# A transformer layer with two mixtures of experts on one core: a shorter routing, an opening loaded in order of need, and a new plan of beats

**Profile.** The page is one execution under the profiler, slowest core; times in us unless marked ns, Lnnn a source line. Parts: engine busy times, 40 slices in busy tenths (PEclk is TensorE's granted clock), DMA queues, the critical chain, the costliest instruction groups (busy, mean ns, idle before and its releaser), DMA issues.

```text
span 1205.4 us, 23434 instructions
## 1 busy us (share of the span) xinstructions
PE 1019.5 (85%) x8694; PEld 792.4 (66%) x8694; DVE 714.6 (59%) x2345; ACT 567.2 (47%) x1286; POOL 461.9 (38%) x720
## 2 busy tenths in 40 slices
PE   2789888788778778989888999997887898898998
PEld 1456655556555555777667788886765677777877
DVE  2566774867667585677676433256787548446241
ACT  1366767565574555643222333223332464554553
POOL 3344544657464564446543000023453532412010
PEclk9998988878796887999888999998998998998999
DMA  7343442222221120200000143120000142330321
GB/s 200 93 138 104 136 125 67 64 80 60 55 78 49 54 71 18 76 4 9 5 4 3 53 125 97 49 99 18 19 23 13 34 103 59 53 107 18 117 69 61
DMA packets 71570, 78.57 MB, mean 65 GB/s; under 512 B 8373, under 2 KB 63908, under 8 KB 71200
## 3 DMA queue, kind: packets, MB, share of 16 engines
q1 hardware_dynamic: 67360, 70.23, 20.5%
q0 software_dynamic: 4096, 6.84, 2.7%
HBM read 38.23 MB, written 11.68 MB: 41 GB/s over the span
## 4 chain that ended last, share of the span: by engine, by line
PE 51%; DVE 21%; POOL 10%; ACT 7%; issue 7%; DMA 2%; SPq 2%; another core or an unknown queue 1%; DVEq 0%; POOLq 0%; ACTq 0%
PE pb L720 5%; PE pb L978 5%; PE pb L968 4%; DVE XB L1074 3%; PE pb L805 3%; PE pb L792 3%; PE pb L794 3%; DVE arena L1106 3%; PE pb L569 2%; POOL arena L1784 2%; PE pb L711 2%; PE pb L712 2%; PE pb L679 2%; PE pb L671 2%; DVE arena L1064 1%
## 5 line engine op out<-in xcount | busy, mean ns | idle before, releaser
L1106 DVE TENSOR_REDUCE arena<-pb 128x4 f32<-128x308 f32 (+1 forms) x256 | 137.0, 577 | 77.1 <-PE pb L536 68.2
L1558 ACT ACTIVATE arena<-pb 77x512 f32<-77x512 f32 (+1 forms) x256 | 139.0, 598 | 85.2 <-PE pb L552 80.3
L1613 ACT ACTIVATE arena<-pb 128x256 f32<-128x256 f32 x128 | 48.7, 385 | 162.4 <-PE pb L712 140.1
L1896 POOL DMA_INDIRECT arena<-yd,arena x64 | 64.3, 1005 | 142.6 <-issue 142.6
L1782 POOL TENSOR_SCALAR arena<-arena 128x4 f32<-128x4 f32 x64 | 12.5, 196 | 237.5 <-DVE arena L1067 235.3
L569 PE MATMUL pb<-arena 77*32 77x128 f32 (+1 forms) x2048 | 97.2, 313 | 3.1 <-ACT arena L1566 1.9
L711 PE MATMUL pb<-XLT,arena 128*128 128x256 f32 x256 | 81.2, 400 | 14.7 <-DVE arena L1259 14.7
L536 PEld LDWEIGHTS pb<-arena 64*128 64x128 bf16 x1024 | 31.0, 104 | 86.1 <-DVE arena L1106 36.1
L1838 POOL DMA_INDIRECT xd<-XB,arena x64 | 64.3, 1004 | 52.2 <-DVE arena L1227 34.7
L536 PE MATMUL pb<-arena 64*128 64x77 bf16 (+1 forms) x1024 | 51.9, 229 | 36.3 <-DVE arena L1106 21.1
L712 PE MATMUL pb<-XLT,arena 128*128 128x256 f32 x256 | 79.8, 395 | 0.0
(11 more groups left out here) (230 smaller groups left out, 2471.9 us busy)
## 6 DMA issues: line engine op xcount, KB each, us to landing
arena<-arena SPq DMA_DIRECT2D x190, 128.0 KB, 2.3
arena<-in_pe SPq DMA_DIRECT2D x32, 514.5 KB
arena<-in_pr SPq DMA_DIRECT2D x8, 768.0 KB, 4.9
arena<-arena SPq DMA_DIRECT2D x48, 77.0 KB
xd<-arena SPq DMA_DIRECT2D x8, 320.0 KB, 3.5
arena<-xd SPq DMA_DIRECT2D x8, 320.0 KB, 5.6
yd<-arena SPq DMA_DIRECT2D x8, 320.0 KB, 5.1
XO<-in_x SPq DMA_DIRECT2D x8, 256.0 KB, 3.5
```

What stands on the lines that cost most here:

```text
L1106: e.tensor_reduce(NM[i % 2][0][:, b, 4 * h:4 * h + 4, h2], bk[h2][:, 0:4 * nk].rearrange("p (t k) -> p t k", t=4), AX, ALU.max, negate=Tru ...
L1558: e.activation(PT[n % 2][0:nk, 512 * hf:512 * hf + 512], bk[2 + hf][0:nk, :], ACT.Exp, scale=SC8).then_inc(a_exp, 1)
L1896: e.indirect_dma_start(G[x % 8], None, yd, bass.IndirectOffsetOnAxis(ap=IDG.bitcast(U32)[:, k, b:b + 1], axis=0), bounds_check=None, oob_i ...
```

**Timings so far.**

- time, median of 3 runs: 1196.68 us (1196.06 to 1198.26)
- profiled execution: 1207.24 us, its span 1205.4 us
- opening, up to the first `s2`: 52.5 us
- beats 0 to 47 / 48 to 127 / 128 to 158: 133.7 / 340.8 / 145.0 us
- routed experts / slots: 108.0 / 425.4 us
- PE busy in the span: 1019.5 us (85%), mean granted clock 0.915 of full
- DVE, ACT, POOL busy: 714.6, 567.2, 461.9 us

**Reference program.**

```
x = x + L0_xattn(layernorm(x), ctx, mask)   # cross-attention over 77 keys, self-attention over 128,
                                            # FFN 128->512->128; 16 heads of 8; after each of the three:
                                            #   h = h@w + b + residual; (h-mu)*rsqrt(var+eps)*g + be
x = x + L0_ffn(layernorm(x))                # 8 experts, top-2 of a token, capacity 640 of 4096 tokens,
                                            # and a shared FFN: silu(x@sg) * (x@su) @ sd
x = x + L1_xattn(layernorm(x), ctx)         # cross-attention both ways, with a gate
x = x + L1_ffn(layernorm(x))                # 8 experts, each expert chooses 33 tokens of a sequence

# L0_ffn, the routing
xn      = x * rsqrt(mean(x*x) + eps);   logits = xn @ router_w.T;   probs = softmax(logits)
topk_p, topk_i = top_k(probs, 2);       rw = topk_p / sum(topk_p)
# a token's place in an expert's queue is the count of earlier tokens that chose this expert;
# places from 640 up are dropped
```

**Modification.**

1. **Routing.** `logits` multiplies by the token's scale while it reads PSUM. `choose` (9 DVE instructions) ranks as before and ends in a running sum of `SEL` over the four sequences with a carried start, `CUM` (one scan over 40 columns). `cum` adds two matmuls in PSUM, the count within the sequence and `ones` times `CUM`, so that the place in the expert's queue comes out whole. `margin` (4) takes the difference of the two chosen logits; ACT's exponential is taken of it [128x4] instead of [128x32]; `counts` (2), `places` (5) and `shares` (5) make indices and weights. DVE has 26 instructions for a group instead of 41.
2. **Plan of beats.** The last norm's steps, `t2`, `router` and the routing of a self unit move later and are spread over more beats; POOL's order within a beat is `ln_scale` and `square`, the affines, `rest_mid` and `rest`, bias adds, scatters; the bias add of the output projection moves from d = -6 to d = 4.
3. **Opening.** x of group 0, mask, constants, x of group 1, weights and half of the context come first, the other half at beat -12, the row vectors last. ACT issues the writes of the mask's parts (4 DMAs instead of 8 on SP) and unit 0's two middle key spreads. Unit 1 is prepared five beats earlier (`prep`). Units 0 and 1 use three PSUM banks for their preparation (`prep_banks`), and unit 0's `s1` alternates between banks 0/1 and 2/3 (`s1_bank`). The two matmuls that fold a bias move from beats -12 to -9 to beats 0 to 3.
4. The loop has one beat more (to 159), and three shared items move from the slots into it.

```diff
-BEAT0, BEAT1 = -24, NCH + 31
+BEAT0, BEAT1 = -24, NCH + 32
+def prep(i):
+    return 8 * i - (5 if i == 1 else 0)
+def prep_banks(i):
+    return (6, 7, 4) if i < 2 else (6, 6, 6)
+def s1_bank(m):
+    return 2 * (m % 2) if m < 8 else 0
+def count_beat(g):
+    return 35 if g < 3 else 33
...
             def cum(g):
-                e.matmul(bk[6][:, 0:32], CST[:, C_LT:C_LT + 128], f2(SEL), start=True, stop=True)
-                e.matmul(bk[6][:, 32:64], ones[:, :], f2(SEL), start=True, stop=True).then_inc(p_cum, 1)
+                c = bk[6][:, 0:32].rearrange("p (b e) -> p b e", b=GB)
+                e.matmul(c, CST[:, C_LT:C_LT + 128], SEL, start=True, stop=False)
+                e.matmul(c, ones[:, :], CUM[:, :, 0:GB].rearrange("p e b -> p b e"), start=False,
+                         stop=True).then_inc(p_cum, 1)
...
-                        if d == 31:
+                        if d == count_beat(g):
                             cum(g)
-                        if d == 27:
+                        if d == 28:
                             t2(g)
+                        if d == 29:
+                            router(g)
...
+                L.tick(e.tensor_tensor(SEL, RR[:, 0], RR[:, 1], ALU.add))
+                L.own_done()
+                e.tensor_tensor_scan(CUM.rearrange("p e b -> p (e b)"), CST[:, C_MK:C_MK + 40],
+                                     SELX.rearrange("p e b -> p (e b)"), 0.0, ALU.mult, ALU.add).then_inc(v_sel, 1)
...
                     if kind == "s":
+                        if d == (41 if g < 4 else 37):
+                            shares(g)
+                        if d == count_beat(g) + 2:
+                            places(g)
                         if d == 32:
-                            route2(g)
-                        if d == 29:
-                            route1(g)
+                            margin(g)
+                        if d == 31:
+                            choose(g)
...
-                        if d in (34, 35, 36, 37):
-                            if g < NG - 1:
-                                scatter(g, d - 34)
-                            elif d < 36:
-                                scatter(g, 2 * (d - 34))
-                                scatter(g, 2 * (d - 34) + 1)
+                        k = d - count_beat(g) - 3
+                        if g < 4 and d in (45, 47, 48, 49):
+                            scatter(g, (45, 47, 48, 49).index(d))
+                        if 4 <= g < NG - 1 and k in range(4):
+                            scatter(g, k)
+                        if g == NG - 1 and k in range(2):
+                            scatter(g, 2 * k)
+                            scatter(g, 2 * k + 1)
```

More of the change, by code:

```diff
@@ L1240, in route2 @@
-                L.own_done()
-                L.tick(e.reciprocal(den, den))
+                L.tick(e.tensor_scalar(w1_, DEN, 1.0, None, ALU.add))
                 L.tick(e.tensor_scalar(IDF, IDF, float(E1 * CAP1), None, ALU.is_lt))
                 L.own_done()
-                for k in range(2):
-                    L.tick(e.tensor_tensor(WT[:, k, gb], WT[:, k, gb], den, ALU.mult))
+                L.tick(e.reciprocal(w0, w1_))
+                L.own_done()
+                L.tick(e.tensor_tensor(w1_, DEN, w0, ALU.mult))
@@ L1267, in dve @@
                     d, (kind, g) = n - 8 * i, UNITS[i]
-                    if kind == "c" and d == -22:
+                    if kind == "c" and n == first(i):
                         L.wait_ge(d_x[g % 4], 16 * (g // 4 + 1))
@@ L1623, in act @@
                 for i in range(NU):
+                    if i < 2 and n - prep(i) == -14:
+                        middle(2 * i + 1, (g_rest, 4 * i + 2), 512)
+                        if i == 0:
+                            L.wait_ge(a_mid, 1)
+                            for s in (1, 4):
+                                e.dma_start(SETS[0][1][s:128:8, :, 0:GB * C], SF[0][2][:, 0:GB * C]) \
+                                    .then_inc(d_qk[0], 16)
+                    if i < 2 and n - prep(i) == -15:
+                        middle(2 * i, (g_rest, 4 * i + 1), GB * nkeys(i))
+                for i in range(NU):
                     d, (kind, g) = n - 8 * i, UNITS[i]
@@ L1850, in pool @@
                     if kind == "s":
-                        if d == 23:
+                        if d == 24:
                             ln_scale(LNF, 2 * g)
-                        if d == 26:
+                        if d == 27:
                             ln_scale(LNF, 2 * g + 1)
+                        if d == 28:
+                            square(g)
+                for i in range(NU):
+                    d, (kind, g) = n - 8 * i, UNITS[i]
+                    x2 = grp(XB, g)
                     if d == 14:
```

328 lines of the change are left out of this document (172 added, 156 removed).

**Forecast.** It took PE's waits to bound the kernel: the PE-DVE chain, and SP's DMA issuing in the opening. Terms -11 + 2 - 17 - 9 = -35 from 1196.7 gave 1162 us, range 1144 to 1183.

**Outcome.** The kernel now needs 3.5% less time.

The changed kernel takes 1152.12 us (median of 4 runs, 1151.59 to 1156.26) against 1196.37 before: a ratio of 0.965, 95% interval 0.9601 to 0.9698, 44 us less. Its profiled execution took 1151.73, close to its median; that of before was 10.6 above its own. So the two profiles differ by 55.5 us of span, about 11 more than the medians.

A forecast was written before the change was run, and what follows sets the result against it.

The forecast's parts named there:

- Opening, -11: Up to the first `s2`: fewer issues on SP and two bank pairs for `s1` start `s2` at 41.5, -11 us.
- beats 0 to 47: +2: Beats 0 to 47: four bias matmuls and a later mask-row spread add 2 us, bounds 0 to +6.
- Beats 48 to 127, -17: Five periods of self and cross units: changed routing and norms save 17 us, bounds -5 and -30.
- rival C: Beats 48 to 127: fewer waits, fewer clock falls, -15 us, total 1147; sign a clock over 0.93; chance 0.19.
- -10 to the second block: Beats 48 to 127: the second routing block, 6.4 us on DVE, becomes small pieces in different beats; -10 us.
- -6 to the norms: Beats 48 to 127: POOL's scale first and applies a beat apart from `t2` cut transposes' 7.2 us waits; -6 us.
- -1 to `choose`: Beats 48 to 127: `choose`, as long as before but one beat later, leaves `to`'s 15.0 us waits but for -1.
- Tail, -9: Beats 128 on: PE's idle time 22.2 to 8 us, -14, against +5 for lost cover; bounds -5 and -14.
- +5 at the first `tx`: End of the tail: the last group's scatters stand later, leaving their cover before the experts about 5 us short.
- B: Waits only move: POOL's `square` and bias add delay the cross norm's scale, `choose` the division; -18, 1179; chance 0.22.
- D: Tail, bound by PE: the clock stays at 1.2 GHz for 100 us more, +15, 1212; chance 0.05.
- E: No change: beats 0 to 47 take back the opening's gain, middle and tail at small bounds; 1195; chance 0.04.

The follow-up runs named there:

- e1: Kernel before with only the new opening and the loop's added beat with its three shared items; routing and POOL's order as before: 1192.38 us, ratio 0.9999.
- e4: Changed kernel with POOL's order within a beat as before; the bias add's beat stayed as changed: 1149.18 us, ratio 0.9642 to the kernel before.
- e8: Changed kernel with the loop ending one beat earlier, three shared items back in the slots: 1153.39 us, ratio 0.9684 to the kernel before.
- e9: Changed kernel timed once more, nothing edited: 1150.85 us, ratio 0.9645 to the kernel before.
- e10: Changed kernel with the bias fold's matmuls and evictions at beat -12, ahead of the first `s1`: 1152.63 us, ratio 0.9653 to the kernel before.
- e6: Changed kernel with unread matmuls added, 20 ahead of the first `s1` and 8 ahead of unit 1's: 1157.44 us, ratio 0.9692 to the kernel before.
- e5: Changed kernel with the last norm's steps, `t2`, router, logits and square at the old beats: 1145.16 us, ratio 0.9607 to the kernel before.
- e2: Kernel of e1 with the shortened routing at the old plan's beats: 1174.03 us, ratio 0.9844 to the kernel before.
- e11: Changed kernel with short routing in blocks at d = 30 and 33, scatters at 35 to 38, norms at new beats: 1178.76 us, ratio 0.9884 to the kernel before.

**Why the prediction was right, and where its terms were off.**

**Opening, -11: right in time of `s2`, worth nothing in the end.** `s1` came at 25.98 (27 forecast) in steps of 0.77 (0.9), unit 1's spreads let `s1` go on at 38.62 (37.4), `s2` at 42.1 (41.5). The step that failed is the next, **"beats 0 to 47: +2"**, with +6 as its bound; it measured +8.2, and 6.6 in e1 (139.3 against 132.7 between the first `s2` and the first instruction of beat 48), so that the opening as a whole is worth 0.9999. Waits make most of it: 17.3 us of PE became 23.0, and 23 to 26 in the profiles of e1, e4, e8, e9 and e10. I priced the four bias matmuls by PE's 0.48 each and did not ask who waits at them: DVE waits 2.0, 2.3 and 2.9 us for PE's half of the fold with the maxima behind it in its queue, and two `s1` wait 1.2 each for them. Nor did I count that `to` would wait 4 us more behind norms. The clock is the other part: unit 0 ran at 0.68 where it had 1.00. e6 did not keep the clock up in unit 0, and e10, which took the fold away, did not bring the time down, so the shares stay open. Of the section "Issuing engines are not separate DMA queues" of the Trainium skill's page "DMA: Bandwidth & Descriptors", by which moving issues to another engine saves only the time of issuing, one can only say that `s2` came 10.4 earlier, more than the 6.4 of issues saved, and that the end time shows neither.

**Beats 48 to 127, -17: the sum of the waits came out by luck, and the clock was left out.** From e1 to the changed kernel, between the first instructions of beats 48 and 128, the stage falls from 337.2 to 308.9 (184.0 to 492.9, PE busy 268.31). Waits fall from 56.3 to 40.6, by 15.7, against 17 forecast; PE's busy time falls from 280.88 to 268.31, by 12.6, for the same matmuls at 0.87 instead of 0.84. The second part is near the 15 that rival C gave to the clock, though C's sign, a clock over 0.93, is not there; and that fewer waits raise the clock is not shown, as e4 and e5 have more waits and a higher clock. At one place of the changed kernel a wait and a fall of the clock stand together (timeline, then windows):

```profile
294.15 0.48 PE L684 MATMUL pb<-CST,arena 128*128 128x128 f32 x1 [1.95 <-DVE arena L1185]
```

```profile
290.00:292.00 2.00, 2.00 (x44) 1.82 (x42) 1.40 (x5) 0.32 (x2) 1.67 (x5) 1.00 0.03 8
292.00:294.00 2.00, 0.20 (x8) 0.00 (x0) 1.77 (x8) 1.29 (x3) 1.32 (x2) 0.98 0.01 4
294.00:296.00 2.00, 1.85 (x15) 1.46 (x17) 1.29 (x4) 0.34 (x2) 1.69 (x3) 0.50 0.09 35
```

PE stands 1.95 us, and behind it goes on at the lower level. The split of the -17 was wrong. I gave -10 to the second block, -6 to the norms, -1 to `choose`; from e1 to the changed kernel `s1` for maxima falls by 5.4 (16.3 to 10.9), transposes for applies by 1.9 (7.2 to 5.3), and `to` by 8.6 (15.9 to 7.3). The corners show that shortening the routing gives about 18 us over the whole kernel (tail included), that its later beats give 27 to 29, and that the norms' move gives nothing or costs 5: with it PE's clock is lower than with the norms at their old beats (0.87 against 0.92). Why the clock is lower with fewer waits is not settled. That `choose` gains nothing at `to` by its later beat holds in the sum: with the norms at their old beats and `choose` at 29 and 31, `to` waits 18.0 and 18.3 (e2, e5). But they are not the same waits: in e2 four of 2.7 to 3.1 stand behind rank, margin and an apply, in e5 none is longer than 2.1 and none stands behind the rank. The second block before has 26 instructions, not 22; nothing hangs on it.

**Tail, -9: right by two errors.** PE's waits fell from 22.2 to 14.7 (136.30 - 121.56), by 7.5 and not by 14; the wait of the shared FFN's first products went from 14.7 to 1.3, better than the 6 forecast, but one transpose waits 4.7 and `ffn2` waits 4.2 for the logits, new. The +5 at the first `tx` did not come: 1.47 instead of 0.61, since the chain of 18.9 us that I took as needed had some 4 us of slack (e8).

**Slots, 0:** -7.2 by the profiles, by the items that left them; 1 to 3 by the medians of e8. By medians, then, the opening with the added beat gave 0 (e1) where the forecast's first two terms had -9, and all the rest -40 where it had -26: the total is right by errors of opposite sign, which is luck.

**The profile as base.** 10.6 us between the profiled execution and the median were told in the sum but not used to ask in which stage they lie; e1's profile puts them in beats 48 to 127.

**Signs.** `s2` near 41, steps of 0.9 and no wait of `s1` above 1.5 held (42.1, 0.77, 1.4). The sums did not: `s1` 10.9 for 5, transposes 5.3 for 2, `to` 7.3 for 14, PE's idle time in the tail 14.7 for 8, the wait at `tx` 1.47 for 5.

**Rivals.** B is out by the time, 1152 against 1179; e4 shows the same for the order, and the bias add's beat is untested. D is out: the tail runs at 0.96. E's first half happened, the opening was given back, but middle and tail held.

**What to carry to other kernels.**

On an engine that works in order, ask in which beat a long block of small instructions stands, and not only how long it is: here other beats gave 27 to 29 us, shortening 18, and they add, while nothing shows that cutting the block into pieces gave anything. When a step is moved, ask on both of its engines what is queued behind the instruction that now waits; an edit priced on one engine is half priced. Before a difference of two profiles is shared out over stages, look for one in which the code is the same and see how far it moves by itself. And take waits and PE's busy time together: e4 has 11 us more waits than the changed kernel and is not slower.

**What the runs showed that was not expected.**

The same matmuls of beats 48 to 127 kept PE busy for 280.9, 277.2, 268.3 and 258.0 us in e1, e2, the changed kernel and e5, by the granted clock (0.84, 0.85, 0.87, 0.92): busy time times clock is 233 to 237 in all four. From e2 to e5 two thirds of what the stage gained, 19.3 of 28.8 us, is this, and no sum of waits shows it. From e11 to the changed kernel, the same move of the routing with the norms at the new beats, it is 3.0 of 14.9. Why it falls so differently stays open. In beats 0 to 47 the same or nearly the same code took from 136.2 to 142.1 us in different profiles, so a single profile tells nothing there below some 6 us. And filling a wait of 7.4 us kept the clock at 2.4 GHz through it, but the unit behind it was no faster than in other profiles of the changed kernel (24.3 us against 23.7 in e8, 23.8 in e9 and 25.4).
